# Reordering the second attention layer of a four-part graph network: early scores, unit 0 first, bias late

### What is the reference?

```python
def rgat_conv(x, W, q, k, b, src, dst, etype, heads, out_ch, n_nodes):
    xr = jnp.einsum('nd,rdf->rnf', x, W)
    oi = xr[etype, dst]
    oj = xr[etype, src]
    qi = oi @ q
    kj = oj @ k
    alpha = jax.nn.leaky_relu(qi + kj, NEG_SLOPE)
    m = jax.ops.segment_max(alpha, dst, num_segments=n_nodes)
    e = jnp.exp(alpha - m[dst])
    z = jax.ops.segment_sum(e, dst, num_segments=n_nodes)
    a = e / (z[dst] + EPS)
    msg = (a[:, :, None] * oj.reshape(-1, heads, out_ch)).reshape(-1, heads * out_ch)
    out = jax.ops.segment_sum(msg, dst, num_segments=n_nodes)
    return out + b

h = jax.nn.elu(rgat_conv(x, W1, q1, k1, b1, ..., HEADS1, OUT1, n))   # layer 1: l == 0
out = rgat_conv(h, W2, q2, k2, b2, ..., HEADS2, OUT2, n)             # layer 2: l == 1, HEADS2 = 1
x = _layernorm(x + out)
```

### Which lines change?

For the second layer alone (l == 1; the first layer's order stays), the scores of relations 0 and 1 are formed, for both units, once their reductions are done, and relation 2's after its own; the key terms are spread in two steps, with 8 filler matmuls between them where 18 stood ahead. ScalarE's copy of relation 2's rows moves behind the scores. VectorE takes unit 0's slope, minimum and count product before unit 1's minimum. ScalarE copies unit 0's transposed probabilities ahead of unit 1's exponential. TensorE issues 8 fillers during that copy, forms the first half of unit 0's sums, transposes unit 1, then forms the second half. The bias is added to xN after the probabilities of both units. The fillers ahead of the first transposing go from 52 to 40.

```diff
--- before.py
+++ after.py
@@ -966,11 +966,10 @@
                     queries_keys(2)
                 else:
                     rows(R3 + 2, 0)
-                    keep_busy(18, 7)
                 if l == 0:
                     pe.wait_ge(qkr_copied, 2)
                 else:
-                    pe.wait_ge(qk_made, 2 * R3 * NT)
+                    pe.wait_ge(qk_made, 2 * (R3 - 1) * NT)
 
                 def spread_keys(h):
 
@@ -982,6 +981,10 @@
                                        qkR[:, r * NODES:(r + 1) * NODES], start=True, stop=True)
                     for c in range(R3 * NT if l == 1 else 0):
                         r, s = divmod(c, NT)
+                        if c == 4:
+                            mm.then_inc(key_spread, 1)
+                            keep_busy(8, 7)
+                            pe.wait_ge(qk_made, 2 * R3 * NT)
                         mm = pe.matmul(PS[:, 4 - h % 2 * 2 + c // 4, (c % 4) * P:(c % 4 + 1) * P],
                                        qkN[:, s, r, H + h:H + h + 1].to_broadcast([P, P]), ident[:], start=True, stop=True)
                     mm.then_inc(key_spread, 1)
@@ -995,14 +998,14 @@
                         mm = pe.transpose(PS[:, 6 + c // 4, (c % 4) * P:(c % 4 + 1) * P], EX[u % 2][:, c * P:(c + 1) * P], ident[:])
                     mm.then_inc(p_turned, 1)
 
-                def weighted_sum(u):
+                def weighted_sum(u, parts=None):
 
                     h, t = divmod(u - u0, NT)
                     pe.wait_ge(pt_copied, u + 1)
                     if l == 0 and u >= 2:
                         pe.wait_ge(evicted, u - 1)
                     width = min(FEAT // H, HALF)
-                    for part in range(FEAT // H // width):
+                    for part in range(FEAT // H // width) if parts is None else parts:
                         at = h * (FEAT // H) + part * width
                         bank = u % 2 if l == 0 else 2 * t + part
                         for c in range(R3 * NT):
@@ -1014,13 +1017,20 @@
                     spread_keys(h)
                     if l == h == 0:
                         turn_queries()
-                keep_busy(30 if l == 0 else 52, 7)
-                for i in range(2 * H):
-                    turn_probs(u0 + i)
-                    if i % 2 == 0 and i // 2 + 2 < H:
-                        spread_keys(i // 2 + 2)
-                    if i:
-                        weighted_sum(u0 + i - 1)
+                keep_busy(30 if l == 0 else 40, 7)
+                if l == 0:
+                    for i in range(2 * H):
+                        turn_probs(u0 + i)
+                        if i % 2 == 0 and i // 2 + 2 < H:
+                            spread_keys(i // 2 + 2)
+                        if i:
+                            weighted_sum(u0 + i - 1)
+                else:
+                    turn_probs(u0)
+                    keep_busy(8, 5)
+                    weighted_sum(u0, (0,))
+                    turn_probs(u0 + 1)
+                    weighted_sum(u0, (1,))
                 weighted_sum(u0 + 2 * H - 1)
                 u0 += 2 * H
                 if l == 0:
@@ -1369,9 +1379,7 @@
 
                 for r in range(R3):
                     for w in range(9 * l + 3 * r, 9 * l + 3 * r + 3):
-                        if w == 9 * l + 8:
-                            if l == 1:
-                                act.wait_ge(qk_made, 2 * R3 * NT)
+                        if w == 8:
                             rows_out(2)
                         if w == 8:
                             act.wait_ge(xr_turned, 8)
@@ -1384,20 +1392,20 @@
                         rows_out(r)
                 if l == 0:
                     act.wait_ge(qkn_copied, 1)
-                else:
-                    act.wait_ge(qk_made, 2 * R3 * NT)
-
-                def scores(u):
+
+                def scores(u, rs=range(R3)):
 
                     h, t = divmod(u - u0, NT)
-                    act.wait_ge(key_spread, u0 // 2 + h + 1)
+                    if l == 0:
+                        act.wait_ge(key_spread, u0 // 2 + h + 1)
                     if u >= 2:
                         act.wait_ge(exp_done, u - 1)
-                    for r in range(R3):
+                    for r in rs:
                         ins = nc.scalar.activation(SC[u % 2][:, r * NODES:(r + 1) * NODES],
                                                    PS[:, 4 - h % 2 * 2 + r // 2, (r % 2) * NODES:(r % 2 + 1) * NODES], ACT.Identity,
                                                    bias=qkN[:, t, r, h:h + 1])
-                    ins.then_inc(score_done, 1)
+                    if r == R3 - 1:
+                        ins.then_inc(score_done, 1)
 
                 def turned_probs(u):
 
@@ -1405,17 +1413,27 @@
                     nc.scalar.copy(PT[u % 2], PS[:, 6:8, :].rearrange("p b (c n) -> p (b c) n", c=4)[:, 0:R3 * NT, :]
                                    ).then_inc(pt_copied, 1)
 
-                scores(u0)
+                if l == 0:
+                    scores(u0)
+                else:
+                    for part, rs in enumerate((range(R3 - 1), (R3 - 1,))):
+                        act.wait_ge(key_spread, HEADS1 + part + 1)
+                        for t in range(NT):
+                            scores(u0 + t, rs)
+                    rows_out(2)
                 for u in range(u0, u0 + 2 * H):
-                    if u + 1 < u0 + 2 * H:
+                    if l == 0 and u + 1 < u0 + 2 * H:
                         scores(u + 1)
                     act.wait_ge(max_ready, u + 1)
                     if u >= 2:
                         act.wait_ge(p_turned, u - 1)
                     nc.scalar.activation(EX[u % 2], SC[u % 2], ACT.Exp, bias=nmax[:, u % 8:u % 8 + 1], scale=-1.0).then_inc(exp_done, 1)
-                    if u > u0:
+                    if l == 1:
+                        turned_probs(u)
+                    elif u:
                         turned_probs(u - 1)
-                turned_probs(u0 + 2 * H - 1)
+                if l == 0:
+                    turned_probs(2 * H - 1)
                 u0 += 2 * H
                 if l == 0:
                     for t in range(NT):
@@ -1866,8 +1884,6 @@
                                     dve.wait_ge(qk_made, n - 3)
                                 V.tensor_tensor_reduce(SEEN[n % 4], row, QKC[:, c, :], 1.0, 0.0, ALU.mult, ALU.add,
                                                        qkN[:, t, r, c:c + 1]).then_inc(qk_made, 1)
-                    if r == 1 and l == 1:
-                        then(V.tensor_tensor(xN[:], xN[:], biasN[:, bias, :].unsqueeze(1).to_broadcast([P, NT, FEAT]), ALU.add))
                 if l == 0:
                     dve.wait_ge(qk_done, 2)
                     V.tensor_scalar(qkR[:, 0:2 * NODES], PS[0:2 * H, 3, :], -1.0, None, ALU.mult).then_inc(qkr_copied, 1)
@@ -1877,12 +1893,15 @@
                     V.tensor_copy(qkN[:], PS[:, 6, 0:NT * R3 * 2 * H].rearrange("p (t r h) -> p t r h", t=NT, r=R3)
                                   ).then_inc(qkn_copied, 1)
 
-                def row_max(u):
-
-                    c = u % 8
+                def sloped(u):
+
                     dve.wait_ge(score_done, u + 1)
                     then(V.scalar_tensor_tensor(out=SC[u % 2], in0=SC[u % 2], scalar=SLOPE, in1=SC[u % 2],
                                                 op0=ALU.mult, op1=ALU.min))
+
+                def row_max(u):
+
+                    c = u % 8
                     V.tensor_tensor_reduce(SC[u % 2], NM[:, (u - u0) % NT, :], SC[u % 2], 1.0, 3e38, ALU.add, ALU.min,
                                            nmax[:, c:c + 1]).then_inc(max_ready, 1)
 
@@ -1903,10 +1922,13 @@
                     dve.wait_ge(elu_exp, t + 1)
                     V.tensor_tensor(hN[:, t, :], hN[:, t, :], flat(xT[:, 3 * t:3 * t + 3, :]), ALU.add).then_inc(att_done, 1)
 
+                sloped(u0)
                 row_max(u0)
                 for u in range(u0, u0 + 2 * H):
                     if u + 1 < u0 + 2 * H:
-                        row_max(u + 1)
+                        sloped(u + 1)
+                        if l == 0:
+                            row_max(u + 1)
                     dve.wait_ge(exp_done, u + 1)
                     c = u % 8
                     V.tensor_tensor_reduce(EX[u % 2], EX[u % 2], CN[:, (u - u0) % NT, :], 1.0, 1e-16, ALU.mult, ALU.add,
@@ -1915,12 +1937,15 @@
                     then(V.reciprocal(zinv[:, c:c + 1], zsum[:, c:c + 1]))
                     if l == 0 and u >= 2:
                         head_out(u - 2)
+                    elif l == 1 and u == u0:
+                        row_max(u + 1)
                 if l == 0:
                     head_out(2 * H - 2)
                     elu(0)
                     head_out(2 * H - 1)
                     elu(1)
                 else:
+                    then(V.tensor_tensor(xN[:], xN[:], biasN[:, bias, :].unsqueeze(1).to_broadcast([P, NT, FEAT]), ALU.add))
```

### Where does the old version spend its time?

How to read it: one execution, slowest core, us unless ns; L and a number is a source line. 1 busy time by engine, 2 the same in 40 slices (tenths; PEclk the granted TensorE clock), 3 DMA queues, 4 the chain that set the end, 5 groups by cost and what they waited for, 6 DMA issues and landing times.

```text
span 1080.9 us, 17705 instructions
## 1 busy us (share of the span) xinstructions
PE 1038.2 (96%) x7436; PEld 856.5 (79%) x7436; DVE 766.2 (71%) x1099; ACT 574.5 (53%) x610; POOL 263.1 (24%) x160
## 2 busy tenths in 40 slices
PE   6999999999999999999899989999999999999997
PEld 5899987445689984545879679966999999999994
DVE  8793855888754237888554484745998989989873
ACT  0432316888633338888224373234767676766650
POOL 3424804889400027988100000000000000000000
PEclk9999999999999999999999999999999999999999
DMA  8033247222042374221424302512978787878750
GB/s 297 13 117 148 89 131 233 66 60 69 2 176 88 121 228 139 59 65 35 153 96 176 117 1 88 203 57 94 323 243 295 236 298 238 290 248 283 255 178 32
DMA packets 82292, 163.20 MB, mean 151 GB/s; under 512 B 4044, under 2 KB 60136, under 8 KB 81918
## 3 DMA queue, kind: packets, MB, share of 16 engines
q1 hardware_dynamic: 80736, 151.86, 41.4%
q0 software_dynamic: 1472, 10.15, 3.3%
HBM read 158.35 MB, written 0.80 MB: 147 GB/s over the span
## 4 chain that ended last, share of the span: by engine, by line
PE 79%; DVE 13%; issue 3%; ACT 2%; POOL 1%; DVEq 0%; POOLq 0%; ACTq 0%
PE PS L1091 20%; PE PS L773 8%; PE PS L944 7%; PE PS L789 5%; PE PS L695 5%; PE PS L582 5%; PE PS L1074 4%; PE PS L512 4%; PE PS L671 4%; PE PS L525 3%; PE PS L594 3%; PE PS L1107 2%; PE PS L1009 2%; PE PS L831 2%; DVE PRD L1690 1%
## 5 line engine op out<-in xcount | busy, mean ns | idle before, releaser
L1943 DVE TENSOR_TENSOR Wlo<-W,Whi 128x2304 fp32r<-128x2304 f32 x68 | 172.1, 2551 | 19.0 <-ACT Whi L1438 19.0
L1438 ACT CAST Whi<-W 128x2304 fp32r<-128x2304 f32 x68 | 144.5, 2127 | 0.2 <-DMA W<-in_L_rel 0.2
L1091 PE MATMUL PS<-Whi,Mhi 128*128 128x384 f32 x408 | 138.1, 338 | 0.0
L1091 PE MATMUL PS<-Wlo,Mhi 128*128 128x384 f32 x408 | 136.6, 335 | 0.0
L1091 PE MATMUL PS<-Whi,Mlo 128*128 128x384 f32 x408 | 136.5, 335 | 0.0
L479 POOL TENSOR_TENSOR PRDP<-arena 128x1024 f32<-128x1024 f32 x48 | 114.7, 2390 | 30.2 <-issue 17.8
L773 PE MATMUL PS<-QH,SEL 128*128 128x512 f32 x384 | 115.9, 422 | 5.2 <-ACT xT L1269 1.4
L1290 ACT ACTIVATE arena<-PS 128x1024 f32<-128x1024 f32 x96 | 98.5, 1026 | 23.6 <-PE PS L773 23.6
L773 PEld LDWEIGHTS PS<-QH,SEL 128*128 128x128 f32 x384 | 64.8, 188 | 55.2 <-DVE PRD L1690 21.3
L1290 ACT ACTIVATE PS<-PS 128x1024 f32<-128x1024 f32 x96 | 97.9, 1020 | 2.6 <-PE PS L773 2.6
L1091 PEld LDWEIGHTS PS<-Whi,Mhi 128*128 128x128 f32 x408 | 76.8, 188 | 0.4 <-DVE Wlo L1943 0.2
(11 more groups left out here) (302 smaller groups left out, 2429.1 us busy)
## 6 DMA issues: line engine op xcount, KB each, us to landing
W<-in_L_rel SPq DMA_DIRECT2D x68, 1152.0 KB, 6.3
W<-in_W_rel SPq DMA_DIRECT2D x6, 2304.0 KB, 8.7
W<-in_W SPq DMA_DIRECT2D x6, 2304.0 KB, 9.2
arena<-in_qU SPq DMA_DIRECT2D x96, 128.0 KB, 2.7
W<-in_WqT SPq DMA_DIRECT2D x4, 2304.0 KB, 9.3
W<-in_W_root SPq DMA_DIRECT2D x2, 2304.0 KB, 13.5
W<-in_WgT SPq DMA_DIRECT2D x2, 2304.0 KB, 9.8
QH<-QH POOLq DMA_DIRECT2D x2, 1536.0 KB, 9.9
```

Of the source, the lines that this page charges most:

```text
L1091: mm = pe.matmul(PS[:, 4 + s % 2, 0:HALF], MS[a][mb][:, k, j * P:(j + 1) * P], WS[b][w % 3][:, k, :], start=n == 0, stop=n == 17)
L1438: nc.scalar.copy(WS[0][w % 3][:], W[(FIRST34 + r) % 2][:, :, q * HALF:(q + 1) * HALF]).then_inc(w_hi, 1)
L1943: V.tensor_tensor(WS[1][w % 3][:], W[(FIRST34 + r) % 2][:, :, q * HALF:(q + 1) * HALF], WS[0][w % 3][:].bitcast(F32), ALU.subtract).then_i ...
```

### What were the times without the change?

| | before |
|---|---|
| median of 3 runs | 1082.29 us (1080.98 to 1083.15) |
| the profiled execution's own time | 1082.61 us |
| its span | 1080.9 us |
| busy TensorE / VectorE / ScalarE / GpSimd | 1038.2 / 766.2 / 574.5 / 263.1 us |
| granted TensorE clock, mean | 0.995 |
| second layer's sums, TensorE (L1009), in the trace | 712.26 to 727.91 us |

### Faster or slower?

Run time stayed within half a per cent, down by 0.37%.

| | before | after |
|---|---|---|
| median | 1082.45 us, 6 runs | 1078.45 us, 6 runs (1077.53 to 1079.55) |
| ratio to before | | 0.9963, 95% interval 0.9953 to 0.9973 |
| profiled execution's own time / span | 1082.61 / 1080.9 us | 1079.55 / 1077.8 us |

The kernel became 4.0 us faster (interval 2.9 to 5.1).

What follows compares the result with a forecast made beforehand. A chain of waits through VectorE, TensorE and ScalarE was taken to bound the second attention layer; its sums would end at 723.2 instead of 727.9, and the 4.7 us stay: 1082.3 - 4.7 = 1077.6 us, range 1076.0 to 1080.2.

Steps and rivals of the forecast that it cites:

- Bias pass: Second attention layer, VectorE: moving the 1.75 us pass behind the second probabilities ends the last reduction at about 700.2, not 702.0.
- Early scores: Second layer: two relations spread and scored from 699.0 to 700.7, so unit 0's scores stand at about 701.1, not 704.9.
- the last four spreading matmuls: TensorE, behind the last reduction: two spread blocks were forecast to remain there, at 0.4 us.
- ScalarE's row copy: ScalarE's copy of the last rows, 701.5 to 703.0 us, was said to just fit ahead of the exponential.
- Unit 0 first, VectorE: Without unit 1's slope and minimum between unit 0's passes, its probabilities come at 705.0 us instead of 709.7.
- Unit 1's transposing inside the sums: TensorE: this 0.85 us splits unit 0's sums, costing what it gives back; sums and transposing take 16.4 us, ending at 723.2.
- The way to slower: Changed pauses lower the clock to 1.2 GHz during about 8 us of sums, costing 8 us: 1085.6 us; slower 0.04.

### Why was the prediction right, and which of its terms were not?

The forecast was 1077.6 us, in a range of 1076.0 to 1080.2; the kernel took 1078.45 us. The main cause of the gain is the one it named: in the second attention layer a chain of waits through VectorE, TensorE and ScalarE became 4.1 us shorter (1.7 by the later bias pass, 1.7 by the early scores, 0.7 by the order of the units), and nothing behind it took that back. From VectorE's first reduction of relation 1 to the end of the attention's sums (the stretch, below), the trace has 34.84 us before and 30.74 after, and from there to the end 353.0 and 352.8 us.

- **Bias pass: right.** Its 1.75 us were said to come back in full, as reductions that were ready stood behind it. With this pass alone moved, the stretch was 33.11 us, 1.73 less. The prediction's reason holds too: the first two reductions out of PSUM ran while the last product was still being formed, and the third began 0.04 us behind its end.
- **Early scores: right in kind, too large by 0.4 us.** VectorE's slope pass was forecast 0.9 us behind the last reduction and came 1.3 behind it. The term that was mis-sized is what remained there: the last four spreading matmuls were put at 0.4 us and took 0.7. No row gives 0.4; even a third of the twelve that took 1.6 us would be 0.53, and that is too little for a short group that begins after a wait. From the start of unit 0's last activation, put at 0.4 us, to VectorE's slope pass it took 0.5 us. With the scores late again the stretch was 32.68 us, 1.94 more than with the whole change; 0.3 of it is ScalarE's row copy running into the exponential. In the changed kernel that copy fits ahead of the exponential, as was said: it ended 0.3 us ahead of it.
- **Unit 0 first, VectorE: right in sum, loosely told.** The prediction said that unit 1's slope and minimum no longer stand between unit 0's passes. Only the minimum left; the slope still runs there (704.66), hidden behind the exponential that VectorE has to await anyway. Forecast 3.9 us from slope to probabilities, measured 4.0 against 4.7 before.
- **Unit 1's transposing inside the sums: right.** It was said to cost what it gives back. The sums started 0.76 us sooner behind the probabilities and lasted 0.76 us longer. With the units in their old order on all engines the stretch was 31.44 us: the whole reordering is worth 0.70 us in the traces. (The prediction has the sums start at 712.4 us before; the trace has 712.26. Nothing hangs on it.)
- **But the orders belong together, which the prediction did not say.** With VectorE's new order and the old one on TensorE and ScalarE, the stretch was 33.80 us, 3.06 more than with both. Of that 1.4 us is waiting: unit 1's probabilities are late now, and the sums stood behind them. The other 1.7 us came with a granted clock of 0.57 over 4 us, for the sums and the transposing ahead of them.
- **The way to slower did not strike in the trace, and its price was too high.** The prediction named a changed pattern of pauses, by which the clock falls during the sums, and priced it at 8 us. In the changed kernel's trace the clock stayed at 1.00 there. In the kernel with the mixed orders it fell behind a pause of 2.29 us, and the sums took 1.6 us more; with 18 fillers in that pause it stayed up and the stretch was 32.12 us. The clock was low for about 4 us only and then rose again, so the price was some five times too high.

The single gains, each taken alone or left out, are 1.73, 1.94 and 0.70 us. They add to 4.37, and 4.10 were measured: the 1.94 hold 0.3 us that the moved row copy costs only when the scores are late.

These gains are read from one trace of each kernel. The medians agree: for each of the six kernels of the experiments the gain by its ratio to the kernel before lies within 0.7 us of the gain of its stretch. But the intervals of these ratios are about 1 us or more to either side, so of the 0.7 and the 0.3 us the medians say nothing.

The forecast gain was 4.7 us and 4.0 were measured. Of the 0.7 us that are missing, 0.6 are this stretch, 30.74 us where the forecast's times make 30.13; what is left is far within the measurement's interval. The profiled execution reached the stretch 1.24 us late, after a longer dip of the clock in the first layer, where thirty fillers took 6.34 us instead of 4.77. There the granted clock was 0.57 from 620 to 623 us and 1.00 from 623 to 626 us before, and 0.50 and 0.52 in the changed kernel. In the six further traces it had fallen earlier (0.50 to 0.57 from 618 to 620 us against 0.79 before), was 0.50 and then 0.65 to 0.83 in the same two stretches, and the fillers took 5.4 to 6.1 us; all seven had the longer dip, also the kernel in which only the bias pass was moved. The code is the same up to there in all eight. Whether the kernel before has the short dip in every execution can't be told from its one trace and stays open; a gain of 4.0 us by the medians beside 4.1 us of the stretch leaves little room for it.

### What carries over to other kernels?

Where fillers keep TensorE busy, follow the chain of waits and write each step against a common start; a pass that serves a later step and stands ahead of a ready one costs its whole length, and can be moved to where its engine waits. Judge a reordering by when the sums end, not by when they start: what starts sooner may be split by what was ahead of it. Price a short group of matmuls behind a wait by a short group of the trace, and move the order of all engines of a chain together; with a new order on one alone the sums waited 1.4 us more, and a pause of 2.29 us arose, behind which the clock fell.

### What did the runs show of the hardware?

The clock fell behind a pause of TensorE of 2.29 us ahead of six transposing matmuls: granted 0.57 from 709 to 713 us, then 1.00 again, with 17.27 us for sums that take 15.65. With 18 fillers in the pause it stayed at 1.00. Pauses of 1.70 us (ahead of the spreading matmuls, in the kernel before), 1.29 us (ahead of the transposing, with the scores late again) and 0.89 us (without the fillers during the copy) left it at 1.00. The Trainium skill (TensorE: Matmul & The Clock Gate, section "Why this matters for your kernels") warns of pauses of TensorE between bursts of matmuls; the traces with and without the filled pause agree with that warning, but the pauses that it names are longer than 2.29 us, and here the measurement decides.

The length of a pause does not settle it. Near 306 us every trace has a pause of 1.84 to 1.87 us, in code that is the same in all. Behind it the granted clock fell in seven of the eight traces, that of before among them (timeline, then windows):

```profile
307.03 0.39 PE L695 MATMUL PS<-Thi,WLhi 128*128 128x256 f32 x1 [1.87 <-DVE Tlo L1718]
308.00:312.00 4.00, 4.00 (x23) 3.76 (x22) 4.00 (x5) 1.47 (x1) 0.00 (x0) 0.57 0.36 143
```

In the eighth, that of the kernel with the mixed orders, it stayed at 1.00:

```profile
306.76 0.39 PE L695 MATMUL PS<-Thi,WLhi 128*128 128x256 f32 x1 [1.87 <-DVE Tlo L1726]
308.00:312.00 4.00, 3.70 (x31) 3.46 (x31) 4.00 (x5) 1.47 (x1) 0.00 (x0) 1.00 0.33 129
```

So the same pause can lower the clock in one execution and leave it in another, and the 2.29 us pause has been seen once.

In the first layer the clock was at 0.51 from 620 to 626 us in the trace of after, although TensorE was busy all the time there; its longest pause in the 10 us ahead was 0.50 us. What ran from 610 to 620 us were the matmuls for queries and keys with 8 output rows, transposing and key spreading. Thirty fillers took between 4.77 and 6.34 us there in eight traces. What lowers the clock at that place was seen only, not tested.
